# A re-planned attention front in a two-batch cross-attention and mixture-of-experts layer

### What is the reference?

```python
x = x + tanh(g_xattn) * xattn(layernorm(x), ctx, Wq, bq, Wk, bk, Wv, bv)
x = x + tanh(g_ffn) * ffn(layernorm(x), w12, w3, gate_w)

def xattn(q_in, k_v, Wq, bq, Wk, bk, Wv, bv):
    q, k, v = q_in @ Wq + bq, k_v @ Wk + bk, k_v @ Wv + bv
    attn = softmax(einsum('bid,bjd->bij', q, k) * 128 ** -0.5)
    return einsum('bij,bjd->bid', attn, v)

def ffn(x, w12, w3, gate_w):                  # 8 experts, hidden 256
    scores = einsum('btd,ed->bte', x, gate_w)
    # softmax over the two best scores, zero for the other experts: total_probs
    h1, h2 = split(einsum('btd,ehd->bteh', x, w12))
    return sum_e(total_probs * einsum('bteh,edh->bted', silu(h1) * h2, w3))
```

### What was edited?

VectorE only takes the statistics of batch 1's x; GpSimd turns them into the inverse root with six small operations. The exps no longer sum: a column of ones, behind the gate columns of the values, gives the sum as a ninth column of a new small matmul (`attend_gate`) that also gives the attended rows' part of the gate scores; the gates' part from x (`x_gate`) is now made for both batches, and the scoring matmuls of batch 1 go. All similarities and exps of batch 1 come ahead of the second half's normalised rows of batch 0. The attended rows of batch 1, their residuals and statistics come a step or two later. The warming matmuls between the front's tiles go. GpSimd makes three of the weights' high parts that ScalarE made. Not shown in the diff: the centring of Wq starts on ScalarE, the values' rows come before the last two similarity tiles, `par_b` is loaded from ScalarE's queue, and the PSUM banks of the front are dealt out anew.

```diff
             power(0, 0, slice(0, T))
-            power(1, 1, slice(0, T))
+            w_high(0)
             w_low(0)
+
+            pool.wait_ge(s_stats1, T)
+            pool.tensor_tensor(out=part_gap[:], in0=stats[:, 1, :, 1], in1=stats[:, 1, :, 4], op=ALU.subtract).then_inc(s_var1, 1)
+            pool.tensor_tensor(out=part_sum[:], in0=stats[:, 1, :, 2], in1=stats[:, 1, :, 5], op=ALU.add).then_inc(s_var1, 1)
...
+            pool.wait_ge(s_var1, 6)
+            pool.tensor_tensor(out=rstd[:, 1], in0=var_eps[:, 1], in1=minus_half[:], op=ALU.pow).then_inc(s_rstd, 1)
+            power(1, 2, HALF_TILES[0])
+            pool.wait_ge(s_xn, T // 2)
+            w_low(1)
+            power(2, 2, HALF_TILES[1])
+            pool.wait_ge(s_xn, T)
+            w_low(2)
...
             def exps(b, i, tops):
                 act.wait_ge(s_top, tops)
-                act.activation(e_row[:, b, i], sim[:, b, i], ACT.Exp, bias=top[:, b, i:i + 1],
-                               accum_out=e_sum[:, b, i:i + 1]).then_inc(s_exp, 1)
+                act.activation(e_row[:, b, i], sim[:, b, i], ACT.Exp, bias=top[:, b, i:i + 1]).then_inc(s_exp, 1)
...
             exps(0, 3, 4)
             exp_columns(0, 2, 2, 2)
+            x_columns(1)
             w_high(1)
-            x_columns(1)
             act.wait_ge(s_xgps, 1)
-            act.activation(xg[:].rearrange("p i e -> p (i e)"), ps_xg[:, 0:T * E], ACT.Copy).then_inc(s_xg, 1)
-            for h in range(2, 5):
-                w_high(h)
+            act.activation(xg[:, 0].rearrange("p i e -> p (i e)"), ps_xg[0], ACT.Copy).then_inc(s_xg[0], 1)
+            w_high(2)
             x2_high(0, 0, HALF_COLS[0])
+            w_high(3)
+            w_high(4)
+            exps(1, 0, T + 1)
+            exps(1, 1, T + 1)
+            exps(1, 2, T + 2)
+            exps(1, 3, T + 2)
             x2_high(0, 1, HALF_COLS[1])
-            for i in range(T):
-                exps(1, i, T + 1 + i // 2)
             act.activation(table_load[:], minus_half[:], ACT.Silu)
-            exp_columns(1, 3, 0, T)
...
-                if s == 0:
+                if s == 1:
+                    exp_columns(1, 3, 0, T)
                     gap(0)
-                if 5 + s < HALVES:
+                if 7 <= 5 + s < HALVES:
                     w_high(5 + s)
...
-            def inverses(b, which_tiles):
-                note(dve.reciprocal(e_inv[:, b, which_tiles], e_sum[:, b, which_tiles]))
+            def inverses(k, b, which_tiles):
+                dve.wait_ge(s_og, k + 1)
+                dve.reciprocal(e_inv[:, b, which_tiles], ps_og[b][:, which_tiles, E]).then_inc(s_inv, 1)
+                dve.wait_ge(s_inv, k + 1)
...
+            def gate_scores(b):
+                part = sc_part if b == 0 else sc[:, 1]
+                chain(dve.tensor_tensor(part, ps_og[b][:, :, 0:E], e_inv[:, b].unsqueeze(2).broadcast_to([P, T, E]), ALU.mult))
+                dve.wait_ge(s_xg[b], 1)
+                dve.tensor_tensor(sc[:, b], part, xg[:, b], ALU.add).then_inc(s_sc[b], 1)
...
             dve.wait_ge(s_x[1], 16)
             for i in range(T):
-                part_stats(1, i, x_in[:, 1, i])
-            variances(1, all_tiles)
+                dve.bn_stats(stats[:, 1, i], x_in[:, 1, i]).then_inc(s_stats1, 1)
...
-            dve.wait_ge(s_exp, T)
-            inverses(0, HALF_TILES[1])
-            all_noted()
+            inverses(1, 0, HALF_TILES[1])
             dve.wait_ge(s_o, 3)
             residual_tile(0, 2)
+            dve.wait_ge(s_o, 4)
             residual_tile(0, 3)
             all_noted()
+            normalise_half(0)
             part_stats(B, 2, x2[:, 0, 2])
-            normalise_half(0)
-            dve.wait_ge(s_xg, 1)
-            score_0(1)
-            score_0(0)
             part_stats(B, 3, x2[:, 0, 3])
             variances(B, HALF_TILES[1])
-            score_0(3)
-            score_0(2)
             x2_low(0, 0, HALF_COLS[0])
-            normalise_half(1)
             dve.wait_ge(s_rstd, 2)
             dve.wait_ge(s_sim, 5)
             sim_tile(1, 0)
             sim_tile(1, 1)
             top_tiles(1, HALF_TILES[0], links[0])
-            x2_low(0, 1, HALF_COLS[1])
+            dve.wait_ge(s_sim, 6)
             sim_tile(1, 2)
             sim_tile(1, 3)
             top_tiles(1, HALF_TILES[1], links[0])
+            normalise_half(1)
+            x2_low(0, 1, HALF_COLS[1])
+            dve.wait_ge(s_xgps, 2)
+            dve.tensor_copy(xg[:, 1].rearrange("p i e -> p (i e)"), ps_xg[1]).then_inc(s_xg[1], 1)
+            gate_scores(0)
...
                 if s == 3:
-                    dve.wait_ge(s_exp, 2 * T)
-                    inverses(1, all_tiles)
-                    dve.wait_ge(s_o, 4)
-                    all_noted()
+                    inverses(2, 1, all_tiles)
+                    gate_scores(1)
+                if s == 4:
+                    dve.wait_ge(s_o, 5)
                     residual_tile(1, 0)
                     residual_tile(1, 1)
-                if s == 4:
+                if s == 5:
                     residual_tile(1, 2)
                     residual_tile(1, 3)
                     all_noted()
                     part_stats(B + 1, 0, x2[:, 1, 0])
                     part_stats(B + 1, 1, x2[:, 1, 1])
-                if s == 5:
+                if s == 6:
                     part_stats(B + 1, 2, x2[:, 1, 2])
                     part_stats(B + 1, 3, x2[:, 1, 3])
                     variances(B + 1, all_tiles)
...
             def attend(b, i):
-                n = DX if b == 0 else D
-                rows = ps_o[0][i][:, 0:DX] if b == 0 else tile_of(ps_o, b, i)
-                return pe.matmul(rows, e_col[:, b, i * P:(i + 1) * P], v_row[:, b, 0:n], start=True, stop=True)
+                rows = ps_o[0][i][:, 0:D] if b == 0 else tile_of(ps_o, b, i)
+                return pe.matmul(rows, e_col[:, b, i * P:(i + 1) * P], v_row[:, b, 0:D], start=True, stop=True)
+
+            def attend_gate(b, i):
+                return pe.matmul(ps_og[b][:, i], e_col[:, b, i * P:(i + 1) * P], v_row[:, b, D:DS], start=True, stop=True)
+
+            def x_gate(b, i):
+                return pe.matmul(ps_xg[b][:, i * E:(i + 1) * E], x_col[:, b, i * P:(i + 1) * P], gate_c, start=True, stop=True)
...
-
-            def gate_scores():
-                for i in range(T):
-                    gate = tiles(ps_gate, 2 * E)[:, i]
-                    cols = slice(i * P, (i + 1) * P)
-                    pe.matmul(gate, x2_hi[:, 1, cols], gate_pair[:].rearrange("p r e -> p (r e)"), start=True, stop=False)
-                    last = pe.matmul(gate[:, 0:E], x2_lo[:, 1, cols], gate_pair[:, 0], start=False, stop=True)
-                return last
...
+            pe.wait_ge(s_zeros, 3)
             pe.wait_ge(s_v, 1)
-            for i in range(2):
-                pe.wait_ge(s_ec, i + 1)
-                attend(0, i).then_inc(s_o, 1)
+            pe.wait_ge(s_ec, 1)
+            attend_gate(0, 0)
+            attend(0, 0).then_inc(s_o, 1)
+            pe.wait_ge(s_ec, 2)
+            attend_gate(0, 1).then_inc(s_og, 1)
+            attend(0, 1).then_inc(s_o, 1)
             exp_transpose_0(2)
+            x_gate(0, 0)
             exp_transpose_0(3).then_inc(s_et, 1)
             x_transposes(1)
             pe.wait_ge(s_ec, 3)
-            attend(0, 2)
+            pe.wait_ge(s_inv, 1)
+            attend_gate(0, 2)
+            attend_gate(0, 3).then_inc(s_og, 1)
+            attend(0, 2).then_inc(s_o, 1)
             attend(0, 3).then_inc(s_o, 1)
-            for i in range(T):
-                last = pe.matmul(ps_xg[:, i * E:(i + 1) * E], x_col[:, 0, i * P:(i + 1) * P], gate_c, start=True, stop=True)
+            for i in range(1, T):
+                last = x_gate(0, i)
             last.then_inc(s_xgps, 1)
-            keep_warm(1, PB[0])
-            pe.wait_ge(s_xc, 2)
-            for i in range(T):
-                last = score(1, i)
-            last.then_inc(s_sim, 1)
-            pe.wait_ge(s_xg, 1)
             x2_transpose(0, 0)
             x2_transpose(0, 1).then_inc(s_x2t, 1)
+            pe.wait_ge(s_xc, 2)
+            score(1, 0)
+            score(1, 1).then_inc(s_sim, 1)
             first, second = HALF_COLS
+            pe.wait_ge(s_xg[0], 1)
             pe.wait_ge(s_wlo, 1)
             pe.wait_ge(s_xhi, 1)
             for part in range(2):
-                if part:
-                    pe.wait_ge(s_sc0, 2)
                 up_part(0, part, False, x2_hi, first, start=True)
                 up_part(0, part, True, x2_hi, first)
             pe.wait_ge(s_wlo, 2)
             for part in range(2):
-                if part:
-                    pe.wait_ge(s_sc0, 3)
                 up_part(1, part, False, x2_hi, first, start=True)
                 up_part(1, part, True, x2_hi, first)
-            x2_transpose(0, 2)
-            x2_transpose(0, 3).then_inc(s_x2t, 1)
             pe.wait_ge(s_xlo, 1)
             for part in range(2):
```

(141 more changed lines are left out.)

15 lines of the change are left out of this document (4 added, 11 removed).

### What does the profiler show before the change?

The page is one execution under the profiler, slowest core; times in us unless marked ns, Lnnn a source line. Parts: engine busy times, 40 slices in busy tenths (PEclk is TensorE's granted clock), DMA queues, the critical chain, the costliest instruction groups (busy, mean ns, idle before and its releaser), DMA issues.

```text
span 94.8 us, 1499 instructions
## 1 busy us (share of the span) xinstructions
PE 87.9 (93%) x430; PEld 70.4 (74%) x430; DVE 64.3 (68%) x185; ACT 65.3 (69%) x144; POOL 64.1 (68%) x69
## 2 busy tenths in 40 slices
PE   5999997988999989999999999999999999999960
PEld 4586795957767557788888788888888888888950
DVE  2199778946899994649399752858966798776031
ACT  5166763699998799976477676298896969862210
POOL 6847372921994999999947576039798498997000
PEclk9999999999999999999999999999999999999998
DMA  1958991000000970000000001893000020000002
GB/s 35 252 220 244 417 425 79 7 0 0 0 0 10 263 290 0 0 0 0 7 0 0 0 3 52 304 404 135 0 0 7 0 111 3 0 0 0 0 27 83
DMA packets 2776, 8.01 MB, mean 84 GB/s; under 512 B 320, under 2 KB 960, under 8 KB 2768
## 3 DMA queue, kind: packets, MB, share of 16 engines
q1 hardware_dynamic: 2624, 7.77, 23.0%
q10 hardware_dynamic: 144, 0.15, 0.5%
HBM read 7.36 MB, written 0.56 MB: 83 GB/s over the span
## 4 chain that ended last, share of the span: by engine, by line
PE 72%; ACT 7%; DVE 7%; DMA 5%; POOL 3%; issue 2%; SPq 1%; ACTq 0%; DVEq 0%
PE H1a L753 10%; PE H2a L753 9%; PE H1b L753 9%; PE H2b L753 9%; DMA x_in<-x 5%; PE Ya L786 5%; PE Ya L790 4%; PE Ya L788 4%; PE Yb L786 3%; PE Yb L790 3%; PE Yb L788 3%; ACT w_hi L327 3%; DVE glu L559 2%; ACT silu L405 2%; DVE stats L471 2%
## 5 line engine op out<-in xcount | busy, mean ns | idle before, releaser
L287 POOL TENSOR_TENSOR hid_lo<-hid,hid_hi 128x512 fp32r<-128x512 f32 x31 | 39.6, 1298 | 10.8 <-ACT hid_hi L411 10.8
L411 ACT ACTIVATE hid_hi<-hid 128x512 fp32r<-128x512 f32 x32 | 19.4, 623 | 2.1 <-DVE hid L569 2.1
L281 POOL TENSOR_TENSOR w_lo<-w_raw,w_hi 128x384 fp32r<-128x384 f32 x16 | 16.0, 1017 | 5.3 <-ACT w_hi L327 4.4
L559 DVE TENSOR_TENSOR glu<-silu,H2a 128x512 f32<-128x512 f32 x16 | 11.0, 688 | 12.2 <-ACT silu L405 9.8
L405 ACT ACTIVATE silu<-H1b 128x512 f32<-128x512 f32 x15 | 8.9, 594 | 6.6 <-PE H1b L753 6.6
L559 DVE TENSOR_TENSOR glu<-silu,H2b 128x512 f32<-128x512 f32 x15 | 10.3, 686 | 4.6 <-ACT silu L405 3.8
L405 ACT ACTIVATE silu<-H1a 128x512 f32<-128x512 f32 x16 | 9.5, 591 | 4.5 <-PE H1a L753 4.4
L569 DVE TENSOR_TENSOR hid<-glu,PBa 128x512 f32<-128x512 f32 x16 | 10.9, 681 | 0.4 <-ACT PBa L367 0.3
L569 DVE TENSOR_TENSOR hid<-glu,PBb 128x512 f32<-128x512 f32 x16 | 10.6, 681 | 0.1
L276 POOL TENSOR_TENSOR rstd<-var_eps,minus_half 128x4 f32<-128x4 f32 (+1 forms) x5 | 4.5, 901 | 5.5 <-DVE var_eps L478 5.5
L327 ACT ACTIVATE w_hi<-w_raw 128x384 fp32r<-128x384 f32 x16 | 8.1, 516 | 0.0
(11 more groups left out here) (222 smaller groups left out, 210.2 us busy)
## 6 DMA issues: line engine op xcount, KB each, us to landing
spread_b<-scratch SPq DMA_DIRECT2D x5, 512.0 KB, 4.8
w_raw<-weights SPq DMA_DIRECT2D x3, 768.0 KB, 6.2
w_raw<-weights SPq DMA_DIRECT2D x2, 384.0 KB, 4.0
spread_b<-scratch SPq DMA_DIRECT2D x1, 768.0 KB, 5.7
x_in<-x SPq DMA_DIRECT2D x2, 256.0 KB, 3.8
out<-x_n SPq DMA_DIRECT2D x1, 256.0 KB, 2.0
out<-x_n SPq DMA_DIRECT2D x2, 128.0 KB, 1.7
par_a<-params_a ACTq DMA_DIRECT2D x1, 142.0 KB, 3.4
```

Source lines behind the costliest of these rows:

```text
L281: pool.tensor_tensor(out=w_lo[:, h], in0=w_raw[:, h], in1=w_hi[:, h], op=ALU.subtract).then_inc(s_wlo, 1)
L287: pool.tensor_tensor(out=hid_lo[:, s % RING], in0=hid[:, s % SHORT], in1=hid_hi[:, s % RING], op=ALU.subtract).then_inc(s_hlo, 1)
L411: act.activation(hid_hi[:, s % RING], hid[:, s % SHORT], ACT.Copy).then_inc(s_hhi, 1)
L559: dve.tensor_tensor(glu[:, s % RING], silu[:, s % SHORT], H2[bank_of(s)][:], ALU.mult).then_inc(s_glu, 1)
```

### How long did it take before?

| what | value |
|---|---|
| median of three runs | 96.62 us (96.52 to 96.65) |
| the profiled execution | 96.62 us, span 94.8 us |
| granted TensorE clock, mean | 0.997 |
| TensorE busy | 87.9 us, 93% |
| VectorE, ScalarE, GpSimd busy | 64.3, 65.3, 64.1 us |
| TensorE busy in 15.1 to 22.8 us | 6.91 of 7.70 us |
| TensorE busy in 22.8 to 33 us | 9.74 of 10.2 us |
| TensorE busy in 60 to 82 us | 22.00 of 22 us |

### What happened to the run time?

Run time went up by 8.5%.

The changed kernel takes 104.63 us (median of 4, 104.06 to 105.56) against 96.57 us before: ratio 1.0849, interval 1.0767 to 1.0931, 8.1 us slower. Executions of one kernel differ here by how long TensorE ran at the lower clock, and the ratios and intervals leave the most disturbed of them out, while medians and ranges keep them. The profiled execution took 104.52 us, with a span of 102.7 us and a mean granted TensorE clock of 0.949 where the kernel before had 0.997. In it TensorE was busy for 93.1 us and idle for 9.6, against 87.9 and 6.9 us before.

The account below looks back on a forecast made before the run. The prediction took TensorE, busy 93% of the span, to bound the kernel; start -1.2, work +0.9 +0.5 +0.95 -0.8 and idle time -0.6 came close to -0.2 us, giving 96.4 us, range 95.4 to 97.3.

Parts of the forecast that it names:

- nearly cancel, as forecast: Whole kernel: added and saved TensorE time are both large and nearly cancel, close to -0.2 us.
- the sum: Whole kernel: start -1.2, work +0.9 +0.5 +0.95 -0.8, idle time -0.6, close to -0.2 us.
- The start: Front: the first expert matmul, at 15.12 us before, would run near 13.9 us, 1.2 us earlier.
- the wait of TensorE for them: Middle: the second half's normalised rows wait for all four similarities and maxima, so TensorE idles about 1.2 us.
- The gain: Middle: the activation table load (1.28 us at 19.41 us) would be followed directly by the first silu.
- TensorE's idle time behind the start: After the first expert matmul: idle time falls from about 2.0 us to 1.4, counted as -0.6 us.
- The strongest way to a slower kernel: Late rows hold GpSimd's inverse root and first low part: about 0.9 us more stall, 97.3 us; chance of slower overall 0.35.
- Batch 1's gate products of the attended rows: Later part: these new products add about 0.95 us of TensorE work.
- its eight scoring matmuls: Later part: the 8 scoring matmuls with hi and lo parts go, saving 0.8 us by their issue.
- its attended rows no longer waited: Middle: the 0.68 us wait ahead of batch 1's attended rows goes, as these come two steps later.

### Why was the prediction wrong?

**The main cause.** The kernel became 8.1 us slower for two reasons in the main: TensorE ran part of the time at 1.2 GHz, and the new order made it wait 2.6 us for one GpSimd result. In the profiled execution three stretches of 3.4 us (from 13.8, 20.6 and 41.1 us) were at the lower clock, worth up to 5 us, and TensorE's busy time rose by 5.2 us, its idle time by 2.7 us. One execution of the changed kernel with five filler matmuls added (matmuls of zeros that only keep TensorE busy, like the warming matmuls that the change took out) ran at a mean clock of 1.000 and took 100.54 us, with the wait of 2.6 us still in the order. Mending GpSimd's order alone, so that the first two low parts of hidden tiles come ahead of batch 1's inverse root, brought 104.63 to 101.58 us. Holding the clock as well, with eleven filler matmuls, brought 98.42 us at a mean clock of 1.000 in all four executions. So about 6.2 of the 8.1 us are these two things. What is left, 1.9 us with the clock held, contains the time of the fillers on the path and a wait of 0.86 us for a gated tile; it was not split further.

Putting the second half's rows back ahead of batch 1's last similarities instead of adding filler, with GpSimd's order mended, brought 98.04 us, though one of four executions took 101.85 us at a mean clock of 0.932. Its profiled execution (97.71 us) still had one stretch at the lower clock, near 14 us, worth up to 1.7 us. Without it that order would take about 96 us, an estimate that no run shows; what the rest of the change adds and saves would then nearly cancel, as forecast.

**The clock was left out of the sum.** The prediction added removed, added and moved work at full-clock durations and came to -0.2 us, 96.4 us, range to 97.3. That step failed: it had no term for the clock, and a wait of TensorE was priced as its own length. The profile before gave no warning, with a mean granted clock of 0.997, but the change took filler out and put waits in at the same time. Two matmuls of 256 columns started 0.22 us apart in a stretch at the lower clock, and 0.12 us apart where the clock held. In profiled executions the second of the three stretches went when the wait of 1.2 us ahead of it went, and the third when the wait of 2.6 us went. That a wait alone makes the clock fall is not shown: in another execution the same 2.6 us was followed by full clock.

**The missing filler was not the simple cause either.** With the four warming matmuls put back at their old places the changed kernel still took 104.14 us, and the kernel before without them showed no clear change (ratio 1.0038, 0.9998 to 1.0078). The old order leaned on them all the same: without them six of ten executions lost some clock, and the worst took 100.06 us. Five fillers, all in the changed kernel's own waits, left 100.54 to 106.03 us; eleven held the clock in all four executions. What lets the first fall near 14 us happen stays open. In the profiled execution with the five fillers the fall came at 11.0 us, ahead of the first of them and of the wait of 0.37 us at 13.4 us, so that wait does not explain it there.

**The start.** The first expert matmul was put at 13.9 us, 1.2 us earlier; it came at 15.10 us against 15.12. The transposes of the first normalised rows came only 0.37 us earlier (13.80 against 14.17 us), and from there to the first expert matmul it took 1.30 us instead of 0.95, with half of batch 1's similarities now in between and the clock low. The clock's part of that is small: with four fillers put back and the fall at 14.7 us the same way took 1.15 us (13.24 to 14.39). That execution was already 0.56 us ahead at the transposes, and the two matmuls of a projection near 5.5 us took 0.53 us in it, 0.72 in the changed kernel; why they differ is open.

**The second half's rows.** The second half of batch 0's normalised rows now stands behind batch 1's similarities, and the wait of TensorE for them was expected and sized rightly: 1.2 us forecast, 1.20 measured. But in return ScalarE's activation table load was to be followed directly by the first silu. The rows came 3.4 us later, the load at 20.80 us instead of 19.41, and the first silu at 23.16 instead of 21.43; even with the clock held, with eleven fillers, it was at 21.61. The gain was booked without moving the load itself.

**A wait that was not in the sum.** ScalarE now makes batch 0's probabilities behind batch 1's transposed exps, one step later, while VectorE still asks for them ahead of the second gated tile. VectorE idled 2.82 us for them and TensorE 0.9 us for that tile. The forecast put TensorE's idle time behind the start at 1.4 us; measured were waits of 1.2, 0.9 and 2.6 us.

**The strongest way to a slower kernel was named rightly, and undersized.** The prediction named it: later residual rows of batch 1 hold GpSimd's inverse root and the first low part of a hidden tile behind it, for 0.9 us more of TensorE's time and 97.3 us in all. Batch 1's residual rows moved one step later, so their statistics ended at 37.76 us, GpSimd idled 2.66 us for them, and the first low part stood behind: TensorE waited 2.60 us for it, 0.41 before, so 2.2 us more where 0.9 was named. GpSimd had the low part's input already at 34.6 us. In the profiled execution a stretch of 3.4 us at the lower clock came behind the wait. Moving the two low parts ahead of the inverse root removed both from the profile and gave 3.05 us back.

**What held.** Batch 1's gate products of the attended rows took 0.96 us where 0.95 was forecast, its eight scoring matmuls went, and its attended rows no longer waited.

### What carries over to other kernels?

When an order is re-planned, look at each in-order engine for an instruction that now waits for a later input, and at what stands behind it: here an inverse root of 1.04 us, itself waiting for late rows, held a low part that could have started at 35.2 us until 39.8 us. Price a new wait of the matmul engine with the clock behind it as well, by rows at either level, above all where filler matmuls are removed in the same change. Test a plan with the clock held as well: that separates the time of its own waits from the clock's.

### What was not expected of the hardware?

The same wait of 2.6 us was followed by 3.4 us at 1.2 GHz in two profiled executions and by full clock in a third, so whether a wait costs clock is not settled by its length in these runs. In the changed kernel with the four warming matmuls back TensorE was recorded busy for 2.51 of the 2.70 us ahead of the fall at 14.7 us. And near 5.7 us the two matmuls of one projection took 0.72 us in five profiles, that of the kernel before without warming (96.51 us) among them, and 0.43 to 0.53 us in three, with the granted clock recorded as 1.00 in all; why stays open.
